# A transformer layer on one core: the end of the last batch rebuilt, and the row maxima turned by one product

## What was changed

In the last batch, the products of quad 7 with the values go into a bank of their own and are issued inside the last attention iteration; VectorE does the small operations of quads 6 and 7 (only the power stays on GpSimd); the transpositions of the attention output wait for the quads they need; the down products of batch B - 2 move from slots 14 to 17 to slots 4 to 7; twelve products whose result nobody reads follow the output projection; the second layer norm runs in halves, its scaling on VectorE; the last down products are issued block by block over four banks, and the output is stored in four parts. In all batches, the maxima of a quad are turned by one transposition of 32 columns in place of four of 8, copied as 32 x 128 in place of 8 x 512, and sent by two DMAs in place of four. The table of slots and of banks is written anew; the slots of all other batches stay.

```diff
@@ tables
-HELD = {"S": 1.0, "ST": 0.9, "OT": 1.5, "MT": 1.4, "X1T": 2.5, "QK": 1.4, ...
+LAST = {
+    "OT": (1, 2), "out": (2, 3), "copy_o": (1,), "normalise": (3, 4),
+    "AT": (0, 10), "attn_high": (1, 11), "attn_low": (1, 12),
...
+    "DN": tuple(4 + n for n in range(NT)), "finish": tuple(6 + n for n in range(NT)),
+}
+LAST_VALUES = (59, 61, 63)
@@ maxima, all batches
-                for slot in range(4):
-                    row = ROWS * slot + SHIFT_ROW
-                    sp.dma_start(q_stack[row:row + 2, q, :],
-                                 max_rows[2 * slot:2 * slot + 2, q % 2, :]).then_inc(shift_loaded[q % 2], 16)
+                for x in range(2):
+                    sp.dma_start(q_stack[SHIFT_ROW + x:P:ROWS, q, :],
+                                 max_rows[16 * x:16 * x + 16, q % 2, :]).then_inc(shift_loaded[q % 2], 16)
...
-                    for t in range(NT):
-                        mm = pe.transpose(d16[0:8, t * P:t * P + P],
-                                          max_parts[:, t].rearrange("p s x -> p (s x)"), identh[:, :])
-                    mm.then_inc(mt_ready, 1)
+                    pe.transpose(d16[0:MAX_ROWS, 0:P], max_parts[:, :, :, :].rearrange("p x s n -> p (x s n)"),
+                                 identh[:, :]).then_inc(mt_ready, 1)
...
-                act.copy(max_rows[:, q % 2, :], d16[0:8, 0:T]).then_inc(mt_used, 1)
+                act.copy(max_rows[:, q % 2, :], d16[0:MAX_ROWS, 0:P]).then_inc(mt_used, 1)
@@ TensorE
-                    pe.wait_ge(o_norm, 8 * b + 8)
+                    pe.wait_ge(o_norm, 8 * b + 4 * n + 4)
...
-                    pe.wait_ge(ln_out[1], 4 * b + 4)
-                    transpose_tiles(d, lambda t: x2n[:, t, n * P:n * P + P], ident[:, :]).then_inc(post_ready, 1)
+                    for t in range(NT):
+                        pe.wait_ge(ln_out[1], 4 * b + t + 1)
+                        mm = pe.transpose(d[:, t * P:t * P + P], x2n[:, t, n * P:n * P + P], ident[:, :])
+                    mm.then_inc(post_ready, 1)
                 elif name in "AB":
-                    pe.wait_ge(post_used, NPOST * b + POST_USED["X2T", 1] + 1)
                     for c in range(EC):
+                        pe.wait_ge(post_used, NPOST * b + POST_USED["X2T", c] + 1)
...
+            def down_last(b):
+                out = [take_bank("DN", n, b) for n in range(NT)]
+                for m in range(NB):
+                    pe.wait_ge(glo_done, NB * b + m + 1)
+                    for n in range(NT):
+                        for part in range(2):
+                            mm = pe.matmul(out[n][:, 0:E], gT[:, part, m, n * P:n * P + P], t2[:, m, :],
+                                           start=(m == 0 and part == 0), stop=(m == NB - 1 and part == 1))
+                        if m == NB - 1:
+                            mm.then_inc(down_ready, 1)
+
+            def keep_busy(n):
+
+                for _ in range(n):
+                    pe.matmul(o_bank[:, :], wqk_parts[:, 0, 0, 0, :], wqk_parts[:, 0, 0, :, :], start=True, stop=True)
...
+                    if i == B and t == 0:
+                        values(B - 1, QUADS - 1, NT - 1)
...
+                    if i == B - 1 and t in LAST_VALUES:
+                        values(B - 1, QUADS - 1, LAST_VALUES.index(t))
...
+                                if (name, n, i) == ("OP", 1, B):
+                                    keep_busy(12)
@@ VectorE
+            def last_squares(n):
+                b, q, w = B - 1, QUADS - 2 + n, last[n]
...
+                dve.tensor_tensor(w.diff, heads[:, :, :, 0], heads[:, :, :, 1], ALU.add).then_inc(last_step[n], 1)
+                dve.wait_ge(last_step[n], 1)
+                dve.tensor_scalar(w.sq, w.diff, SQUARE_MAX, -SQUARE_MAX, ALU.min, ALU.max).then_inc(last_step[n], 1)
+                dve.wait_ge(last_step[n], 2)
+                dve.tensor_tensor(w.sq, w.sq, w.sq, ALU.mult).then_inc(last_step[n], 1)
+                dve.wait_ge(last_step[n], 3)
+                dve.tensor_reduce(w.sum, w.sq.rearrange("p n a e -> p (n a) e"), AX.X, ALU.add).then_inc(last_step[n], 1)
+                dve.wait_ge(last_step[n], 4)
+                dve.tensor_tensor(w.ms, w.sum, eps[:, :], ALU.add).then_inc(last_step[n], 1)
...
+            def last_layer_norm(b):
+                wait(dve, ln_out[1], 4 * b)
+                for h in range(2):
+                    residual(b, h)
+                    dve.wait_ge(post_used, NPOST * b + POST_USED["OP", h] + 1)
+                    ln_stats(1, x2[:, b % 2], b, [2 * h, 2 * h + 1])
+                    dve.wait_ge(ln_step[1], 8 * b + 4 * h + 2)
+                    ln_aggregate_tiles(1, [2 * h, 2 * h + 1])
...
+                for n in range(NT):
+                    dve.wait_ge(ln_rstd[1], b + n // 2 + 1)
+                    dve.tensor_scalar(x2n[:, n, :], x2[:, b % 2, n, :], mean_var[1][:, n, 0:1], rstd[1][:, n:n + 1],
+                                      ALU.subtract, ALU.mult).then_inc(ln_out[1], 1)
```

More of the change, by code:

```diff
@@ L17 @@
+from collections import namedtuple
 from contextlib import ExitStack
@@ L64 @@
 AHEAD = 18
[L69 to L127, removed]
+Last = namedtuple("Last", "diff sq sum ms inside rms rms_in")
@@ new lines @@
+PLAN = {
+    "OT": tuple(8 * k + 1 for k in range(QUADS)), "MT": tuple(8 * k + 2 for k in range(QUADS)),
+    "out": tuple(8 * k + 2 for k in range(QUADS)), "max_rows": tuple(8 * k + 3 for k in range(QUADS)),
+    "copy_o": tuple(8 * k + 7 for k in range(QUADS)),
+    "X1T": (6, 8), "xh_high": (7, 9), "xh_low": (8, 10),
+    "QK": (11, 13, 15, 19), "raw": (12, 14, 16, 20), "cast": (21, 21, 35, 35),
+    "V": (29, 31), "v": (30, 32),
+    "AT": (17, 18), "attn_high": (18, 19), "attn_low": (19, 20),
+    "OP": (21, 23), "residual": (23, 25),
+    "X2T": (30, 32), "x2_high": (31, 33), "x2_low": (32, 34),
+    "A": (35, 39, 45, 49, 53, 59), "tanh": (36, 40, 46, 50, 54, 60), "gate_a": (37, 41, 47, 51, 55, 61),
+    "B": (37, 43, 47, 51, 55, 61), "gate_b": (38, 44, 48, 52, 56, 62), "g_high": (38, 44, 48, 52, 56, 62),
+    "g_low": (39, 45, 49, 53, 57, 63),
[3 rows of a table added]
+    "split": tuple(8 * k + 6 for k in range(QUADS)),
+    "normalise": (3, 11, 19, 32, 38, 43, 51, 59),
+    "rope": (14,) * 6 + (22,) * 4 + (31,) * 4 + (37,) * 2,
+    "down_weights": (4, 7, 11),
+}
@@ new lines, with on @@
+LAST_VALUES = (59, 61, 63)
+CATEGORY = {"OT": "att", "MT": "att", "X1T": "pre", "QK": "pre", "V": "pre", "AT": "post", "OP": "post", "X2T": "post", "B": "post", "A": "post",
+            "DN": "down"}
+READ = {"OT": "out", "MT": "max_rows", "X1T": "xh_low", "QK": "raw", "V": "v", "AT": "attn_low", "OP": "residual", "X2T": "x2_low", "A": "gate_a",
+        "B": "gate_b", "DN": "finish"}
+def on(name, t, i):
+    plan = LAST if i == B and name in LAST else PLAN
+    return [n for n, slot in enumerate(plan[name]) if slot == t]
@@ L130, in _banks @@
 def _banks():
     free = [0.0] * 7
-    for _ in range(4):
-        bank = {}
+    tables = []
+    for turn in range(5):
+        bank, last = {}, turn == 4
         for t in range(8 * QUADS):
[L136 to L140, removed]
+            items = [("S", (2 * (t + AHEAD) + j) % TILES, t + 1.0 + 0.4 * j) for j in range(2) if not last or 2 * (t + AHEAD) < TILES]
+            items += [("ST", 2 * t + j, t + 0.9 + 0.4 * j) for j in range(2)]
+            items += [(name, n, PLAN[READ[name]][n] + 0.5) for name, cat in CATEGORY.items() for n in on(name, t, 0)
+                      if not last or cat != "pre"]
+            for name, n, end in items:
+                x = min(range(6 if last and t >= LAST_VALUES[0] - 3 else 7), key=lambda x: free[x])
@@ L141, in _banks @@
                 bank[name, n] = x
-                free[x] = t + HELD[name] + (0.4 * (n % 2) if name in ("S", "ST") else 0)
+                free[x] = end
         free = [f - 8 * QUADS for f in free]
-    return bank
-BANK = _banks()
+        tables.append(bank)
+    after = {("AT", 0): 0, ("OT", 0): 1, ("OT", 1): 2, ("AT", 1): 4, ("OP", 0): 5, ("OP", 1): 0, ("X2T", 0): 3, ("X2T", 1): 4}
+    after |= {("DN", n): (3, 5, 0, 1)[n] for n in range(NT)}
+    after |= {(name, m): (2 * m + "AB".index(name)) % 3 for name in "AB" for m in range(NB)}
@@ L148 @@
+    return tables[3], tables[4], after, {("DN", n): 3 + n for n in range(NT)}
+BANK, ENDING, AFTER, STORED = _banks()
+SPARE = 6
 PRE_USED = {("X1T", c): c for c in range(EC)} | {("QK", j): 2 + j for j in range(4)} | {("V", h): 6 + h for h in range(2)}
@@ L252, in build @@
         rstd = [sb(f"rstd{n}", [P, NT], F32) for n in (1, 2)]
+        spare = x_pre[:, :, :].rearrange("p n e -> p (n e)")
+        last = (
+            Last(o_diff[:, :, :, :], o_sq[:, :, :, :], o_sum[:, :, 0], o_ms[:, :], o_in[:, :], o_rms[:, :], o_rms_in[:, :]),
+            Last(*(spare[:, P * n:P * n + P].rearrange("p (n a e) -> p n a e", n=NT, a=2) for n in range(2)),
+                 *(spare[:, 2 * P + 8 * n:2 * P + 8 * n + 8] for n in range(5))),
+        )
```

(146 more changed lines are left out.)

140 lines of the change are left out of this document (57 added, 83 removed), and 3 rows, old and new, of the table PLAN.

## What the kernel has to compute

```python
def _layernorm(x, axis=-1, eps=1e-05):
    m = jnp.mean(x, axis=axis, keepdims=True)
    v = jnp.var(x, axis=axis, keepdims=True)
    return (x - m) / jnp.sqrt(v + eps)

# attention: q, k in 32 half heads of 8, rotated; v in 16 heads of 16
p1 = jax.nn.softmax(s1, axis=-1)
o1 = jnp.einsum('bhts,bshd->bthd', p1, v)
p2 = jax.nn.softmax(s2, axis=-1)
o2 = jnp.einsum('bhts,bshd->bthd', p2, v)
attn = o1 - lam * o2
rms = jax.lax.rsqrt(jnp.mean(attn * attn, axis=-1, keepdims=True) + EPS)
attn = attn * rms * gamma
attn = attn * (1.0 - LAMBDA_INIT)
...
x = x + attention(_layernorm(x))
# feed-forward: h1 = xn @ w1q.T, h3 = xn @ w3q.T
g = jax.nn.silu(h1) * h3
x = x + jnp.einsum('bsh,dh->bsd', g, w2q)
```

## Baseline

| | before |
|---|---|
| median of 3 runs | 956.23 us |
| the profiled execution: its own time, its span | 953.61 us, 951.8 us |
| busy of the span: PE, DVE, ACT, POOL | 89%, 87%, 77%, 68% |
| PE and DVE busy between 200 and 880 us | 645.9 and 639.2 us of 680 |
| granted clock of TensorE, 200 to 880 us | 1.00 |
| granted clock, 909 to 915, 915 to 927, 927 to 940 us | 0.74, 0.81, 0.79 |

### Profiler output for the unedited kernel

One profiled execution on the slowest core, in us unless ns is written; L12 is line 12 of the kernel. 1 busy time (PEld: TensorE's weight loads), 2 busy tenths in 40 slices (PEclk: granted clock), 3 DMA queues, 4 the chain that ended last, 5 costly groups with the idle time before them and its releaser, 6 DMA issues. The chain is left out here.

```text
span 951.8 us, 18257 instructions
## 1 busy us (share of the span) xinstructions
PE 847.3 (89%) x6152; PEld 318.1 (33%) x6152; DVE 830.6 (87%) x1529; ACT 732.7 (77%) x1379; POOL 647.3 (68%) x1257
## 2 busy tenths in 40 slices
PE   4369888999999998999999998999999999999847
PEld 1112322233333333343333333343333333333334
DVE  6997898799999999899999999989999999996224
ACT  2137987789978898889978898889978898879603
POOL 1389774688658885778658785778658875438632
PEclk9659998799999999999999999999999999999989
DMA  6400022002120122012010122012110221000000
GB/s 202 155 23 2 35 91 79 2 34 74 30 67 3 56 91 79 2 58 90 21 60 3 69 89 69 2 57 90 47 35 1 91 68 46 3 24 1 24 22 23
DMA packets 41918, 47.93 MB, mean 50 GB/s; under 512 B 3894, under 2 KB 34402, under 8 KB 41826
## 3 DMA queue, kind: packets, MB, share of 16 engines
q1 hardware_dynamic: 41826, 46.76, 15.1%
HBM read 29.45 MB, written 17.30 MB: 49 GB/s over the span
## 5 line engine op out<-in xcount | busy, mean ns | idle before, releaser
L806 DVE TENSOR_REDUCE row_max<-bank 128x1 f32<-128x512 f32 x1024 | 644.0, 681 | 49.4 <-PE bank L529 46.5
L672 ACT ACTIVATE probs<-bank 128x512 f32<-128x512 f32 x1024 | 558.8, 599 | 81.8 <-PE bank L519 76.8
L519 PE MATMUL bank<-q_stack,k_stack 32*128 32x512 f16 x1024 | 250.3, 391 | 27.6 <-DVE row_max L806 13.7
L540 PE MATMUL o_bank<-probs,v_sb 128*17 128x512 f32 x2048 | 273.4, 607 | 1.1 <-ACT o_sb L697 1.1
L529 PE MATMUL bank<-k_stack,q_stack 32*128 32x512 f16 x1024 | 217.6, 397 | 27.5 <-DVE row_max L806 22.9
L529 PEld LDWEIGHTS bank<-k_stack,q_stack 32*128 32x128 f16 x1024 | 52.0, 91 | 262.6 <-ACT probs L672 119.3
L1137 POOL TENSOR_TENSOR o_rms<-o_ms,minus_half 128x8 f32<-128x8 f32 x64 | 106.5, 1664 | 5.0
L598 PE MATMUL bank<-x2T,t 128*114 128x512 f16 x384 | 103.0, 397 | 4.2 <-DVE x2T L857 1.5
L519 PEld LDWEIGHTS bank<-q_stack,k_stack 32*128 32x128 f16 x1024 | 64.1, 91 | 86.6 <-ACT probs L672 32.4
L1152 POOL TENSOR_TENSOR gT<-x1n,gT 114x512 f16<-114x512 f32 x48 | 55.6, 1158 | 34.4 <-ACT gT L737 34.4
L1120 POOL TENSOR_TENSOR o_diff<-o_scaled 128x128 f32<-128x128 f32 x64 | 29.3, 459 | 55.6 <-DVE o_scaled L820 55.5
(11 more groups left out here) (126 smaller groups left out, 993.9 us busy)
## 6 DMA issues: line engine op xcount, KB each, us to landing
q_stack<-stack_q SPq DMA_DIRECT2D x64, 128.0 KB, 2.3
k_stack<-stack_k SPq DMA_DIRECT2D x64, 128.0 KB, 2.4
x_pre<-in_x SPq DMA_DIRECT2D x8, 512.0 KB, 4.0
stack_q<-parts SPq DMA_DIRECT2D x8, 512.0 KB, 2.8
stack_k<-parts SPq DMA_DIRECT2D x8, 512.0 KB, 3.2
q_stack<-max_rows SPq DMA_DIRECT2D x256, 2.0 KB
x_res<-in_x SPq DMA_DIRECT2D x8, 512.0 KB, 4.1
out<-x SPq DMA_DIRECT2D x8, 512.0 KB, 3.4
```

The costliest lines, as they stand in the source:

```text
L519: pe.matmul(bank[:, :], k_stack[rows, q, chunk * P:chunk * P + P], q_stack[rows, q, :], start=True, stop=True).then_inc(st_ready, 1)
L540: mm = pe.matmul(o_bank[32 * slot:32 * slot + VD + 1, :], v_sb[:, b % 2, c, head, :], probs[:, q % 2, c, slot, :], start=(c == 0), stop=(c ...
L672: act.activation(probs[:, q % 2, chunk, 2 * pair + j, :], banks[BANK["ST", 16 * q + n]][:, :], ACT.Exp, scale=exp_unit).then_inc(exp_done, 1)
L806: dve.tensor_reduce(row_max[:, q % 2, m // 2, max_slot(m, j):max_slot(m, j) + 1], banks[BANK["S", 16 * q + 2 * m + j]][:, :], AX.X, ALU.ma ...
```

## On the chip

Change in run time: -2.5%.

| | before | after |
|---|---|---|
| median of 4 runs | 957.0 us | 931.2 us (928.03 to 934.31) |
| ratio to before, 95% interval | | 0.9753 (0.9725 to 0.9782) |
| the profiled execution: its own time, its span | 953.61, 951.8 us | 932.22, 930.4 us |

The ratio and its interval are those on record; the two medians divided give 0.973, which lies inside the interval.

What follows compares the result with a forecast made beforehand. The prediction took the ending as a single serial chain of 57 us and, in the steady part, TensorE as full as VectorE. It summed 956.2 - 16 (ending) - 5 (steady part) = 935 us, between 926 and 944.

Steps and rivals of the forecast that it cites:

- The ending shrinks by about 16 us: After the last batch's probabilities: 57 us form a single chain with nothing overlapping, and the change shortens it by about 16 us.
- The second transposition of the attention output starts 8 us sooner: Ending: quad 7 no longer waits for o_bank, VectorE takes the small operations, foreign products come earlier; some 8 us sooner.
- The foreign down products come off the chain: Ending: a foreign down product of 2.35 us stood between two transpositions on the chain; such products now come earlier.
- Layer norm in halves, 3 us: Ending: four scalings of 2.19 us and the aggregation for all tiles become overlapping halves, 3 us less.
- Twelve filler products behind the output projection give back 2 us of the up products: Ending: 44 up products took 12.47 us, partly at the lower clock; fillers return about 2 us unless running into layer norm.
- Down products by blocks and the store in parts, 3 us: Ending: 8 instead of 38 down products wait for the last gate, four 0.48 us finishes queue; 3 us less with split store.
- The steady part gains 5 us, a third of what TensorE gets back: Steady part: one maxima product for four frees some 15 us of TensorE; VectorE lets perhaps a third through, about 5 us.
- The new table may take or give a little: Bank table: its new layout may cost or gain a little; no size was given.
- The strongest way to the other side: Counter-case: new job and bank order delays scores 0.4 us in 64 quads, costing 26 us against 21 gained; 961 us.

## Looking back

### Why the prediction was right, and where its terms were wrong

The forecast was 935 us (926 to 944); measured were 931.2 us, a ratio of 0.9753 (0.9725 to 0.9782) to before. The main cause of the gain is the shorter chain after the last batch's attention: from the last exponential to the end it takes 44.6 us in place of 56.4, which is 11.8 of the 21.4 us between the two profiled spans. In the traces of four other kernels with the new ending it takes 44.0 to 45.0 us, in one with the old ending 55.7 us. The second is the one product for the row maxima: 6.6 us when it alone was put into the old kernel (ratio 0.9931, 0.9904 to 0.9958), and everything else without it 17.7 us (0.9814). The third had not been foreseen: a bank layout of its own in the last attention iteration, which became 3.0 us shorter in the trace; with the steady layout there the changed kernel took 935.5 us, against 929.7 us for one with the new layout there on the same chip.

Point by point:

- *The ending shrinks by about 16 us, because nothing overlaps there.* The mechanism held, its size was 11.8 us. Two of its terms, the transposition and the up products, were too large, and a loss of 1.4 us was not in the sum.
- *The second transposition of the attention output starts 8 us sooner.* It was 5.8 us. The estimate of 8 us has no room for a wait in VectorE's program order: the rounding rest of the first attention tile, which waits for ScalarE's copy, stood ahead of quad 6's small operations, and their first, the reciprocal, began 4.04 us after the last exponential. With that one operation moved behind, it began at 2.17 us and the attention output was ready 1.8 us sooner. The transposition itself came only 0.8 us sooner, since TensorE was then still busy with down products, so 1.3 of the missing 2.2 us stay unexplained.
- *The foreign down products come off the chain.* They did, but the 24 output products behind them went from 2.78 to 4.14 us, which isn't in the sum. Between 898.4 and 901.8 us the granted clock was 0.50, the lower level of 1.2 GHz. TensorE had idled before that, from 894.7 to 896.8 us and again from 897.5 to 899.0 us. When the same down products lasted until the second transposition, the clock stayed at 1.00 (894.3 to 897.0 us in that run) and the output products took 2.78 us. The other traces agree: the output products took 4.14 to 5.28 us in all five kernels whose down products end 2 us before that transposition, and 2.78 us in the three others. Before, the dip lay in the foreign down product itself and in the transposition ahead of it (clock 0.74 from 909 to 915 us), and the clock was up again when the output products began. So the products that had been in the way had also spared the output products the lower clock. The Trainium skill, "TensorE: Matmul & The Clock Gate", Part 1, states that the throttled state is the default and that activity releases it. The rows of this ending agree.
- *Layer norm in halves, 3 us.* It was 3.6 us, from 11.1 to 7.5 us between the first residual and the first up product.
- *Twelve filler products behind the output projection give back 2 us of the up products.* The up products gained 1.0 us, and no gain from the fillers is shown: without them the 48 took 12.71 us, with them 12.36 us in the changed kernel but 12.68 us in three variants of it. The clock fell again behind them, in the wait for the layer norm's rounding, for 3.4 us in place of 6.9, but in those variants as much of the low stretch lay on the up products as without fillers. The 1.0 us itself is within what the clock does: with the old ending and the one product alone the up products took 11.99 us, and with the four products put back into the changed kernel 11.15 us, the clock at 1.00 throughout. Three banks for the up products where there were five may also cost something: their weight loads wait for VectorE's gate, shown below in the changed kernel's timeline, where before no such wait stood between those products.
- *Down products by blocks and the store in parts, 3 us.* It was 2.8 us.
- *The steady part gains 5 us, a third of what TensorE gets back.* Five batches of the steady part became 5.0 us shorter together, and the time of the product alone, 6.6 us (2.6 us either way), agrees; the reasoning was wrong in a part. TensorE gained 0.17 us a quad and not 0.29, since one product of 32 columns takes 219 ns where four of 8 took 386, and ScalarE gained 0.32 us (573 to 253 ns). By the shortest batch of each trace the product brings 0.4 to 0.5 us a batch (105.56 us before, 105.07 with it alone, 105.06 without it in the changed kernel, 104.68 with both), about half of what was gained. Over seven batches that is some 3.5 us, an estimate; where the rest of the 6.6 us comes from no trace shows.
- *The new table may take or give a little.* This was too small by 3 us. In the last attention iteration no scores and projections run ahead for another batch, but the old table kept banks for them. Laid out without them the iteration took 96.3 us in place of 99.3, and 100.2 us (less a clock dip of 0.8) with the steady table put in. Its first seven quads show the layout's share, 84.2 us in place of 88.0; the last quad gave 0.9 us back (12.2 in place of 11.2). The new table of the steady iterations did nothing that the time shows: with the old one in place it was 929.7 us.

That the sum came out is in part luck, since its errors cancelled: 4 us too much for the ending, 3 us too little for the last attention iteration, and a little too little elsewhere, so that 21 us were forecast and 21.4 lie between the spans. The medians, 25.8 us apart, say somewhat more. The strongest way to the other side, a new order that holds up the scores, did not come about: the batch period fell from 105.7 to 104.7 us.

VectorE's order at the start of the ending (changed kernel): the rounding rest, then the reciprocal.

```profile
889.22 0.69 DVE L881 TENSOR_TENSOR attnT<-bank,attnT 128x512 f16<-128x512 f32 x1 [6.15 <-ACT attnT L759]
889.83 0.25 DVE L853 RECIPROCAL o_recip<-bank 128x16 f32<-128x16 f32 x1
```

The output products, before and after:

```profile
914.37 2.78 PE L587 MATMUL bank<-wo_parts,attnT 128*128 128x256 f16 x24 [1.49 <-DVE attnT L842]
```

```profile
899.00 4.14 PE L595 MATMUL bank<-wo_parts,attnT 128*128 128x256 f16 x24 [1.54 <-DVE attnT L881]
```

The waits for the gate (weight loads of the up products, changed kernel; the bracket gives the idle time before and what ended it):

```profile
914.98 1.48 PEld L608 LDWEIGHTS bank<-x2T,t 128*114 128x114 f16 x8 [0.30 <-DVE gate L902]
916.71 1.48 PEld L608 LDWEIGHTS bank<-x2T,t 128*114 128x114 f16 x8 [0.25 <-DVE gate L902]
918.49 1.48 PEld L608 LDWEIGHTS bank<-x2T,t 128*114 128x114 f16 x8 [0.30 <-DVE gate L902]
920.57 0.61 PEld L608 LDWEIGHTS bank<-x2T,t 128*114 128x114 f16 x4 [0.60 <-DVE gate L902]
```

And the clock around the output products (changed kernel, then the one whose down products lasted until the transposition; columns: stretch, its length, busy time and count of PE, PEld, DVE, ACT, POOL, granted clock, DMA share, GB/s):

```profile
889.30:894.80 5.50, 5.43 (x50) 4.61 (x48) 4.85 (x19) 0.00 (x0) 2.00 (x2) 1.00 0.00 0
898.40:901.80 3.40, 2.80 (x14) 1.97 (x15) 0.46 (x1) 0.00 (x0) 0.00 (x0) 0.50 0.49 159
902.90:905.80 2.90, 2.83 (x15) 1.13 (x12) 2.73 (x12) 0.00 (x0) 0.70 (x1) 1.00 0.00 0
908.60:912.00 3.40, 2.72 (x7) 1.47 (x8) 1.13 (x2) 0.98 (x2) 0.00 (x0) 0.51 0.00 0
```

```profile
885.50:892.30 6.80, 5.53 (x51) 4.72 (x50) 5.61 (x21) 0.00 (x0) 3.29 (x2) 1.00 0.00 0
894.30:897.00 2.70, 2.67 (x25) 2.42 (x26) 1.07 (x2) 0.00 (x0) 0.00 (x0) 1.00 0.45 148
```

Open: the 0.4 to 0.5 us a batch that neither the product nor the steady bank table brings. Candidates are small shifts in VectorE's order around the layer norms' statistics; that was not tried. What three banks cost the up products was read from the waits and not tried with five. The first two batches end between 259.8 and 267.5 us over the traces, with the lower clock in different places, so a single profile says little about them.

### What to carry to other kernels

A pipeline's ending is a chain of its own: add it up piece by piece, and look in each engine's program order for an operation that waits on somebody else ahead of the one that the chain needs. Work taken off the chain may have kept TensorE's clock up, so look at the granted clock of the products that follow and try leaving such work where TensorE would idle. Judge a filler by more than one trace: the clock falls in other places from execution to execution, and here the first pair of traces credited the fillers with 0.4 us that the others don't show. When an iteration loses part of its jobs, lay its banks out anew: here the iteration became 3.0 us shorter for a few lines.

### What the runs showed of the hardware

The granted clock also falls in the steady part, and not in each execution at the same places. At the start of the last attention iteration of the run with the steady banks, TensorE was busy for 3.40 of 3.40 us at 0.50 (the lower level), and that quad took 13.2 us in place of 12.4. But it had idled for 1.86 us until 788.04 us, 1.6 us before the fall:

```profile
788.04 0.39 PE L537 MATMUL bank<-k_stack,q_stack 32*128 32x512 f16 x2 [1.86 <-DVE row_max L845]
```

```profile
789.60:793.00 3.40, 3.40 (x20) 1.13 (x17) 3.16 (x7) 2.20 (x5) 0.82 (x3) 0.50 0.30 107
```

Such an idle stands at the end of the batches, and it does not always bring a fall: in the changed kernel the clock fell after the 1.87 us that ended at 580.05 us (0.50 from 581.0 to 584.4 us) and stayed at 1.00 after the 1.87 us that ended at 370.68 us.

In the kernel before such a stretch lasted 17 us in the second batch (clock 0.50 from 161.9 to 172.5 us with TensorE busy for 10.26 of 10.60 us), after idle times of 1.16, 0.84 and 1.05 us between 155.6 and 161.4 us. The second batch took 110.8 us there, and 103.2 to 105.8 us in the other traces.
